# End part of a graph layer: two additions per group of buckets on GpSimd, and VectorE at work on three groups in turn

### What does this kernel compute?

```python
h = relu(layernorm(x))
score = relu(concat(h[src], edge_attr, h[dst]) @ W_att1.T + b_att1) @ W_att2.T + b_att2
alpha = softmax of score over the edges of one src
msg = segment_sum(alpha * (h @ W_lin.T + b_lin)[dst], src)
i_r, i_z, i_n = split(h @ W_ih.T + b_ih)          # "gi", made early in the kernel
h_r, h_z, h_n = split(msg @ W_hh.T + b_hh)
r, z = sigmoid(i_r + h_r), sigmoid(i_z + h_z)
n = tanh(i_n + r * h_n)
new_h = (1 - z) * n + z * msg                      # = n + z * (msg - n)
out = x + where(deg > 0, new_h, h)
```

### What was edited?

GpSimd adds the GRU's input part to the argument of the tanh (`add_inputs`) and adds `tanh + x` to the mixed state (`add_mix`), both VectorE's before, beside its own `add_x`. VectorE's turn is now: the gates' sum of group n+1, the product of the tanh's argument of group n, the predicated copy of group n-2, the subtraction and product of the mix of group n-1. TensorE and ScalarE run the same program as before.

```diff
--- before.py
+++ after.py
@@ -265,6 +265,7 @@
         accs_kept, norm_ready, norm_turned, norm_T_kept, wide_made, wide_used = sems(
             "accs_kept", "norm_ready", "norm_turned", "norm_T_kept", "wide_made", "wide_used")
         none_f_ready, none_ready, new_x_ready = sems("none_f_ready", "none_ready", "new_x_ready")
+        new_part, mix_part, mix_in = sems("new_part", "mix_part", "mix_in")
         gate_in, gate_ready, new_in, new_ready, result_ready, stored = sems(
             "gate_in", "gate_ready", "new_in", "new_ready", "result_ready", "stored")
 
@@ -443,11 +444,33 @@
             pool.wait_ge(none_f_ready, 1)
             pool.nop(nofuse=True)
             g.tensor_copy(none[:, :, :], none_f[:, :].unsqueeze(2).broadcast_to((LO, HI, D))).then_inc(none_ready, 1)
-            for n in range(UNITS):
+
+            def add_inputs(n):
+                at = unit(n)
+                pool.wait_ge(new_part, n + 1)
+                pool.nop(nofuse=True)
+                g.tensor_tensor(new[:, at, :], new[:, at, :], gi[:, at, 2 * D:3 * D], ALU.add).then_inc(new_in, 1)
+
+            def add_x(n):
                 at = unit(n)
                 pool.wait_ge(new_ready, n + 1)
                 pool.nop(nofuse=True)
                 g.tensor_tensor(new_x[:, at, :], gate_n[:, at, :], xs[:, at, :], ALU.add).then_inc(new_x_ready, 1)
+
+            def add_mix(n):
+                at = unit(n)
+                pool.wait_ge(mix_part, n + 1)
+                pool.wait_ge(new_x_ready, n + 1)
+                pool.nop(nofuse=True)
+                g.tensor_tensor(mix[:, at, :], mix[:, at, :], new_x[:, at, :], ALU.add).then_inc(mix_in, 1)
+
+            for n in range(UNITS + 2):
+                if n < UNITS:
+                    add_inputs(n)
+                if 0 <= n - 2 < UNITS:
+                    add_mix(n - 2)
+                if 0 <= n - 1 < UNITS:
+                    add_x(n - 1)
 
         @block.scalar
         def _(act):
@@ -1186,9 +1209,8 @@
             def new_from(n):
                 at = unit(n)
                 dve.wait_ge(gate_ready, n + 1)
-                st.link(v.tensor_tensor(new[:, at, :], wide_at_of(n)[:, :, 3 * D:4 * D], gate[:, at, 0:D],
-                                        ALU.mult))
-                v.tensor_tensor(new[:, at, :], new[:, at, :], gi[:, at, 2 * D:3 * D], ALU.add).then_inc(new_in, 1)
+                v.tensor_tensor(new[:, at, :], wide_at_of(n)[:, :, 3 * D:4 * D], gate[:, at, 0:D],
+                                ALU.mult).then_inc(new_part, 1)
 
             def mix_states(n):
                 at = unit(n)
@@ -1196,20 +1218,25 @@
                 v.tensor_tensor(mix[:, at, :], wide_at_of(n)[:, :, 0:D], gate_n[:, at, :], ALU.subtract
                                 ).then_inc(wide_used, 1)
                 dve.wait_ge(wide_used, n + 1)
-                st.link(v.tensor_tensor(mix[:, at, :], mix[:, at, :], gate[:, at, D:2 * D], ALU.mult))
-                dve.wait_ge(new_x_ready, n + 1)
-                st.link(v.tensor_tensor(mix[:, at, :], mix[:, at, :], new_x[:, at, :], ALU.add))
+                v.tensor_tensor(mix[:, at, :], mix[:, at, :], gate[:, at, D:2 * D], ALU.mult).then_inc(mix_part, 1)
+
+            def keep_unreached(n):
+                at = unit(n)
+                dve.wait_ge(mix_in, n + 1)
                 dve.wait_ge(none_ready, 1)
                 dve.nop(nofuse=True)
                 v.copy_predicated(mix[:, at, :], none[:, at, :], h[:, at, :]).then_inc(result_ready, 1)
 
+            gates_from(0)
             for n in range(UNITS + 2):
+                if n + 1 < UNITS:
+                    gates_from(n + 1)
+                if n < UNITS:
+                    new_from(n)
                 if n >= 2:
-                    mix_states(n - 2)
-                if n < UNITS:
-                    gates_from(n)
+                    keep_unreached(n - 2)
                 if 0 <= n - 1 < UNITS:
-                    new_from(n - 1)
+                    mix_states(n - 1)
 
 
 def layout(x, src, dst, edge_attr_16, **w):
```

### What does the profiler show before the change?

How to read it: one execution, slowest core, us unless ns; L and a number is a source line. 1 busy time by engine, 2 the same in 40 slices (tenths; PEclk the granted TensorE clock), 3 DMA queues, 4 the chain that set the end, 5 groups by cost and what they waited for, 6 DMA issues and landing times.

```text
span 1252.2 us, 20835 instructions
## 1 busy us (share of the span) xinstructions
PE 606.4 (48%) x5439; PEld 495.0 (40%) x5439; DVE 741.0 (59%) x2964; ACT 362.0 (29%) x1391; POOL 882.5 (70%) x872
## 2 busy tenths in 40 slices
PE   0322222110000000004798878899888888889783
PEld 0100000000000000003687667778777767768672
DVE  8964232323313131003688888888887788888756
ACT  0221111110000000001444444444444444444442
POOL 3777777777777777776777777777777777777001
PEclk9999999999999999999778988877877888886766
DMA  9212010101000000007765555555556555556300
GB/s 310 86 27 54 19 41 14 45 10 45 10 10 11 11 10 11 10 11 275 221 171 164 157 161 156 163 165 148 160 164 166 165 157 153 164 164 139 63 2 26
DMA packets 105328, 126.52 MB, mean 101 GB/s; under 512 B 21294, under 2 KB 88716, under 8 KB 103802
## 3 DMA queue, kind: packets, MB, share of 16 engines
q1 hardware_dynamic: 70490, 69.82, 18.7%
q0 software_dynamic: 34432, 52.44, 16.9%
q10 hardware_dynamic: 288, 2.93, 0.6%
HBM read 107.55 MB, written 17.55 MB: 100 GB/s over the span
## 4 chain that ended last, share of the span: by engine, by line
POOL 33%; DVE 26%; issue 19%; PE 9%; ACT 5%; DMA 3%; ACTq 3%; SPq 1%; DVEq 0%; POOLq 0%
POOL sorted_rows L424 33%; DVE acc L1101 7%; DVE weighed L1021 5%; DVE onehot L1004 4%; ACT accs L571 3%; DVE tops L1043 3%; PE psum L691 2%; ACTq L561 2%; PE psum L694 2%; DMA window<-src_table 2%; PE psum L735 1%; SPq L391 1%; DVE hidden L1014 1%; PE psum L672 1%; DVE runs L1053 1%
## 5 line engine op out<-in xcount | busy, mean ns | idle before, releaser
L438 POOL DMA_INDIRECT got<-dst_table,entries x440 | 455.3, 1035 | 138.9 <-issue 122.8
L424 POOL DMA_INDIRECT sorted_rows<-pay,addr x416 | 415.3, 998 | 144.4 <-issue 126.5
L691 PE MATMUL psum<-window,onehot_T 125*128 125x144 bf16 x1320 | 190.3, 264 | 20.4 <-DMA window<-src_table 13.3
L672 PE MATMUL psum<-ident_b,onehot 128*126 128x128 bf16 x440 | 57.2, 267 | 290.4 <-DVE onehot L1004 290.4
L694 PE MATMUL psum<-edge_w,feat_T 100*128 100x144 bf16 x1320 | 191.5, 265 | 0.0
L672 PEld LDWEIGHTS psum<-ident_b,onehot 128*126 128x126 bf16 x440 | 45.5, 176 | 296.9 <-DVE onehot L1004 291.9
L735 PE MATMUL psum<-scaled,onehot_f 128*125 128x65 f32 x880 | 131.4, 304 | 31.6 <-DVE acc L1101 27.6
L868 DVE TENSOR_TENSOR edge_rest<-edges,pay 128x256 f32<-128x256 f32 (+2 forms) x27 | 11.2, 413 | 227.9 <-ACT pay L465 227.9
L735 PEld LDWEIGHTS psum<-scaled,onehot_f 128*125 128x125 f32 x880 | 121.8, 218 | 36.8 <-DVE acc L1101 32.2
L661 PE MATMUL psum<-wp,hcT 65*128 65x480 f32 x50 | 48.5, 1073 | 169.8 <-ACT hcT L478 169.8
L691 PEld LDWEIGHTS psum<-window,onehot_T 125*128 125x128 bf16 x1320 | 120.5, 118 | 25.4 <-DMA window<-src_table 14.0
(11 more groups left out here) (187 smaller groups left out, 943.3 us busy)
## 6 DMA issues: line engine op xcount, KB each, us to landing
window<-src_table SPq DMA_DIRECT2D x440, 108.0 KB
got<-dst_table,entries POOLq DMA_INDIRECT x440
sorted_rows<-pay,addr POOLq DMA_INDIRECT x416, 2.1
entries<-sorted_rows SPq DMA_DIRECT2D x4, 1352.0 KB, 10.9
sorted_rows<-pad_rows SPq DMA_DIRECT2D x2, 1430.0 KB, 12.5
sorted_rows<-pad_rows ACTq DMA_DIRECT2D x2, 1430.0 KB, 14.2
src_table<-tab_split SPq DMA_DIRECT2D x5, 540.0 KB
dst_table<-tab_dst SPq DMA_DIRECT2D x5, 507.8 KB
```

The lines of the kernel that those rows point to most:

```text
L424: g.indirect_dma_start(sorted_rows, bass.IndirectOffsetOnAxis(ap=addr[0:lanes, CUTS[c] + k:CUTS[c] + k + 1], axis=0), pay[s][0:lanes, k, : ...
L438: g.indirect_dma_start(got[s][:, k, :], None, dst_table, bass.IndirectOffsetOnAxis(ap=entries[:, i * OCT + k, C_DST:C_DST + 1].bitcast(U32 ...
L672: t.transpose(onehot_ps[q][:, k % QUAD, :], onehot[i % TURNED][:, k, :], ident_b[:, :])
L691: t.matmul(o, onehot_T[i % TURNED][0:LO, k, :], window[par][0:LO, k, part * H1:(part + 1) * H1], start=(part == 0), stop=False)
```

### What were the times without the change?

| what | value |
|---|---|
| time, median of three runs | 1256.04 us (1252.97 to 1260.65) |
| profiled execution, its own time | 1254.04 us |
| its span | 1252.2 us |
| busy over the span | PE 606.4 us, DVE 741.0 us, ACT 362.0 us, POOL 882.5 us |
| the normalised sums, VectorE (L1174), begin | 1214.92 us |
| gates' sum (L1183), starts of the 3rd to 6th | 1224.55, 1228.56, 1232.55, 1236.55 us |
| last predicated copy (L1204) begins | 1245.85 us, lasts 0.23 us |

### What did the forecast say?

The prediction took a serial loop through TensorE, VectorE and GpSimd to bind the end part, 5.6 us a group against 4.0; 5.5 us, plus possible low-clock sets at 2 us each, was taken as 7 us: 1262.5 us, range 1256 to 1269.

### Did it help?

New time over old: 1.0102, so slower.

The changed kernel took 1269.32 us (median of six runs, 1264.81 to 1276.57) where the kernel before took 1256.18 us (median of six, 1252.97 to 1260.65). The ratio is 1.0102, with a 95% interval of 1.0079 to 1.0126: slower by about 13 us, 9.9 to 15.8 us. The profiled execution took 1268.01 us.

A forecast was written before the change was run, and what follows sets the result against it.

The forecast's parts named there:

- the two waits: In the last 36 us: TensorE's matmuls wait for VectorE's subtraction three groups before; the predicated copy waits for GpSimd's additions.
- VectorE's predicated copy at 0.35 us: Copy's price in the loop from subtraction to subtraction, counted from its start to the next operation's start: 0.35 us.
- the low clock at 1.5 us: One or two more matmul sets at the low clock, 2 us each on top; 1.5 us taken into the 7 us.
- TensorE's matmuls exposed by the reuse of banks three groups back: Between subtraction and gates' sum, matmuls stand exposed: 0.15 us handover plus 1.96 us, or 3.75 us at low clock.
- GpSimd's trip of 1.7 us a turn: Each turn's predicated copy waits for two GpSimd additions of 0.72 us with handovers of 0.1 to 0.15 us, about 1.7 us.
- its walk at the high clock: Seven groups walked, first three losing little, small last cheap, two extra GpSimd trips at the end: last copy 5.5 us later.
- Its loop: From subtraction to subtraction, through TensorE, VectorE and GpSimd: 5.6 us a group against 4.0, binding from the fourth group on.
- The variation between runs: Earlier, untouched stages varied over 7.7 us between runs; a favourable draw could hide the loss, at about 1255 us.

### Why was the prediction wrong?

The direction and the two waits were right, the size was not: the forecast was 7 us more in the end part, 1262.5 us, with a range to 1269, and the kernel took 1269.3 us, 13 us slower; 10.85 us of it show in the end part. (With the 1256.04 us known then, 7 us more is 1263.0; the half microsecond changes nothing.) The step that failed is the pricing of two terms of the sum: VectorE's predicated copy at 0.35 us, where it took 0.76 us, 2.0 us too little over five turns, and the low clock at 1.5 us, where it cost 4.0 us. How near the range came is partly chance: eight more executions of the same kernel had a median of 1267.3 us, inside it, and the ratios of the two sets, 1.0102 and 1.0082, lie on either side of the 1% at which the forecast had put its chances (0.90 within, 0.08 slower). The two terms are too small in either case.

**The main cause.** The new order of VectorE's turn and GpSimd's new additions put every group of the end part into one loop in series. TensorE may refill the PSUM banks only after VectorE's subtraction, VectorE now wants the refilled banks right behind that subtraction, and then its predicated copy waits for GpSimd, which first makes an addition that depends on what VectorE has only just done. A group takes 7.8 us instead of 4.0 us, and the end part 42.0 us instead of 31.2 us. Taking either of the two waits out of the loop, with all additions left on GpSimd, removed most of the loss: the end part took 33.15 us (GpSimd takes the mixed state first) and 32.4 us (VectorE takes the gates' sum after the copy), and 30.5 us with both taken out. With the additions back on VectorE in the new order it took 35.7 us. So neither the order nor GpSimd's additions alone are the loss; it is the two together.

**TensorE's matmuls exposed by the reuse of banks three groups back: right.** The forecast had VectorE wait for the refilled banks from the fourth group on. It waited 9.4 us there, where it had not waited at all before.

**GpSimd's trip of 1.7 us a turn: right.** The copy waited 1.7 us for it in four turns.

**VectorE's copy at 0.35 us: too low, and the first of two terms mis-sized.** That was its price in the kernel before, where GpSimd stood idle at that moment. In the changed kernel GpSimd's third addition begins 0.17 us ahead of the copy, and the copy takes 0.85 us instead of 0.45 in five turns, all on the chain: 2.0 us that the sum did not have. This is read from the rows; no run takes away the blocking alone. It ends 0.30 us after GpSimd's addition does. Where the copy began first, with GpSimd taking the mixed state first, it took 0.44 us and GpSimd's addition was held instead (0.77 us for 0.72). The sign was in the profile before: the product of two SBUF operands took 0.65 us beside an addition on GpSimd, when the equal additions on VectorE took 0.42. The Trainium skill says this in "SBUF — State Buffer", section "SBUF: two separate sides": a VectorE operation with two SBUF inputs and a GpSimd operation that reads SBUF need the same port pair, whichever starts first has it for the whole instruction, and the other is blocked. The trace agrees, for the copy with a predicate too: it ended 0.30 us after GpSimd's addition did, and a subtraction with an operand in PSUM was not held by an addition under way (0.41 us). For GpSimd it agrees in who is held, less in how long: the addition that began 0.23 us behind the copy's start had 0.21 us of the copy left to wait for, and lost 0.05 us.

**The low clock at 1.5 us: too low, and the larger of the two.** The forecast named 2 us for each of one or two sets of matmuls and took 1.5 us, less than one of them, into the likeliest time (its 7 us less the 5.5 us of its walk at the high clock). Both full sets behind 1230 us ran at 1.2 GHz, 3.75 us each for 1.96, and the small group's took 1.19 us for 0.99. With TensorE kept busy in its idle time, by matmuls of no use, the full sets took 1.99 us, and the end part fell from 42.0 to 38.0 us: 4.0 us for the clock. The profile before already held a 3.75 us set and a granted clock of 0.50 from 1231 us on, with TensorE busier (17.2 us of the 31.2 us of the end part) than it was after (19.7 us of 42.0). Cheap where it was hidden, it was to be counted in full once the set was exposed. The Trainium skill, "TensorE: Matmul & The Clock Gate", section "What's actually happening", has it that the throttled clock is the default and activity releases it; the run with these matmuls agrees: granted 0.72 and then 1.00 from 1230 to 1242 us, against 0.50 without them.

**The sum again.** The forecast's 5.5 us, from walking the seven groups at the high clock, with 4.0 us for the clock and 2.0 us for the blocked copies, is 11.5 us; the end part grew by 10.85 us. With TensorE kept busy it grew by 6.8 us, of which 2.0 us are the copies, so the walk at the high clock was 0.7 us too long. Its loop was right: 5.6 us a group, with 0.4 us for the blocked copy, is 6.0 us, and a group took 5.96 us there.

**The other side.** The variation between runs was named as what might hide the loss. It did not, but it is not small: the kernel before ranged from 1249.06 to 1265.34 us in 46 later executions. With the additions back on VectorE the whole took 1.0001 of before (0.9982 to 1.0020) though its end part was 4.5 us longer, and with GpSimd taking the mixed state first 1.0062 (1.0039 to 1.0085) though its end part was only 2.0 us longer. The granted clock of these executions may account for some 2 us of the second difference, by estimate; where the rest of those 4 to 6 us went stays open.

### What carries over to other kernels?

When a loop over engines is rotated, write for every engine what its first operation of a turn needs and who made that how long ago, the release of reused buffers included; an operation that needs something finished at the very end of the turn before turns overlapped work into a chain. A helper engine that works in order should take first what depends on old work. And where work comes out of the shadow onto the chain, price it as it then runs: at the clock that the trace shows there, and with the neighbour on the shared port awake.

### What was not expected of the hardware?

- A predicated copy of 125x256 with all operands in SBUF took 0.45 us alone and 0.85 us when it began 0.17 us after the start of a 0.72 us addition on GpSimd; when it began 0.23 us ahead of such an addition it took 0.44 us, and GpSimd's addition 0.77 us. So a start earlier by some tenths of a microsecond moves the cost from one engine to the other.
- GpSimd's addition of two 125x256 f32 tiles took 0.72 us and VectorE's 0.42 us; handing over from VectorE to GpSimd took 0.15 us, back 0.13 us, from VectorE to TensorE 0.15 us, and from TensorE to VectorE 0.02 to 0.04 us.
- Twelve 128x128 matmuls of no use before the fourth group's set and thirty before each later one, some 1.8 us of them at the high clock, brought the two sets that had taken 3.75 us to 1.99 us, and the end part from 42.0 to 38.0 us.
